# Moving two products of a recurrent layer (sines and cosines with the bases of keys and of queries) from VectorE to GpSimd, between two small powers

## The chip, the cores and the metric

The kernel runs on one core of one Trainium2 chip. The metric is the device time of one launch in microseconds. The kernel before has a median of 464.62 us over three runs (462.94 to 464.74).

Engines are named as the profile names them: PE is TensorE, DVE is VectorE, ACT is ScalarE, POOL is GpSimd, SP is SyncE, whose queue issues all transfers.

## The reference

The input is 16 sequences of 512 tokens with 128 features, in float32. Each token is normalised; then a block `s` and a gate `g` are computed of it, and the result is `x + s * g`:

```python
x = L0_attn_x
xn = _layernorm(x, axis=-1)
s = _L0_attn_ref(xn, ...)
g = _silu(_L0_ffn_ref(xn, L0_ffn_weight_q, L0_ffn_weight_scale, L0_ffn_bias))
x = x + s * g
```

`_L0_ffn_ref` is a quantised 128x128 product. `_L0_attn_ref` is a recurrent mixer and a gated feed-forward, with an RMS norm ahead of each. The mixer is this, with `B`, `C`, `dt` and `u` from a projection and a convolution over four tokens:

```python
def step(carry, inp):
    w, ys = carry
    dt_t, B_t, C_t, u_t = inp
    S = 1.0 / (1.0 + dt_t[:, :, None] ** 2 * A[None])
    ...
    w = Sb * (w - dtb * Ab * ys + dtb * Bu)
    ys = ys + dtb * w
    o = jnp.einsum('bhdn,bn->bhd', ys, C_t)
    return ((w, ys), o)
...
h = x + _mixer(_rmsnorm(x, norm1_w), ...)
hn = _rmsnorm(h, norm2_w)
ffn = jax.nn.silu(hn @ gate_w.T) * (hn @ up_w.T) @ down_w.T
return h + ffn
```

Each step turns the pair (w, ys) by an angle and shrinks it. So the kernel writes the scan as products of matrices over chunks of 128 tokens: keys and queries are a base (decay, `dt`, `B` or `C`) times the sine or the cosine of the angle summed up to that token.

## The kernel before

The 16 sequences are taken in eight pairs (`PAIRS`), 1,024 tokens each. Every engine runs its own list of instructions, written out by hand as a function `stage(k, par)` that is called for k from -1 to 7, and the engines meet at semaphores (`wait_ge`, `then_inc`). Stage k works on three pairs at once: it finishes pair k (scores, state, outputs, `h`, feed-forward, store), prepares the mixer of pair n = k + 1 (angles, keys, queries, projections, convolution), and normalises pair k + 2. Stage -1 only prepares; stage 7 only finishes. The seven stages 0 to 6 do both. Nothing is planned by a scheduler: an engine does its instructions in the order in which they are written, and what waits holds up all behind it on that engine.

What the change touches lies in the middle of a stage.

- `h` of pair k is added up on DVE for the first and then the second sequence (L1127, `add_mixer`). ACT squares it and sums over the features (L784, `squares`, eight instructions, four for each sequence, with a load of the table of functions between the two groups). POOL takes the power -1/2 of four numbers per partition (L319, `factors_of_h`). DVE multiplies `h` by the result into `hn` (L1145, `rms_normalise_h`); PE transposes it (L547), and ACT copies the transpose (L788). The gate and up projections follow on PE (L532), with a silu on ACT (L970).
- Keys and queries of pair n. DVE makes the bases `kb` (L1238, L1228) and `qm` (L1241); ACT makes the sine, the cosine and its negative in `trig` (L884, L888, L889). The products are `keys` (L1234, `kk`) and `queries` (L1247, `qq`): each multiplies two rows of 512 out of `trig` with one base, 1,024 results per partition. SP then moves them to another layout with four transfers each (L258), which POOL awaits in L359 (`ke`) and L364 (`q0`). PE needs `ke` at L454, and the rest at the scores L467.

POOL's part of the stage, with n = k + 1:

```python
if has_cur(k):
    for b in range(BP):
        factors_of_h(k, b)
if has_next(k):
    ...
    pool.wait_ge(rt_in, LANES_IN * (n + 1))
    pool.wait_ge(kc_in, LANES_IN * (n + 1))
```

and DVE's:

```python
rms_normalise_h(k, 0)
if has_norm(k):
    shift_of_tokens(k + 2)
keys()
rms_normalise_h(k, 1)
queries()
convolve(n, nxt, 0, W1)
feed(0)
```

Behind that DVE does three taps of the convolution (L1080), a product of the feed-forward (L1187), and, for pair k + 2, `rms_normalise` (L1051), which waits for ACT's normalised tokens (L896).

Of the kernel before, what the change touches and what calls it, by code (L numbers as in the profile page):

```python
# [18 lines left out]
ALU = mybir.AluOpType  # L19
# [7 lines left out]
P = 128  # L27
NB, SEQ = 16, 512
BP = 2
# [40 lines left out]
def build(nc, x, w_in, w_rep, w_gu, w_out, w_down, w_q, cols, rows, out):  # L70
# [3 lines left out]
    with ExitStack() as ctx:  # L74
# [210 lines left out]
        def _(pool):  # L285
# [28 lines left out]
            def factors_of_h(k, b):  # L314


                js = slice(CB * b, CB * b + CB)
                pool.wait_ge(h_sq, NT * k + CB * b + CB)
                TT(hst[:, 1, js], hst[:, 0, js], mhalf[:, js], ALU.pow).then_inc(h_rstd, 1)  # L319
# [4 lines left out]
            def stage(k, par):  # L324
# [23 lines left out]
                        norm_factors(k + 2)  # L348

                if has_cur(k):  # L350
                    for b in range(BP):
                        factors_of_h(k, b)
                if has_next(k):
                    blocks = "p c (k t) -> p c k t"
                    pool.wait_ge(rt_in, LANES_IN * (n + 1))
# [663 lines left out]
        def _(dve):  # L1019
# [157 lines left out]
            def stage(k, par):  # L1177
# [49 lines left out]
                    dve.wait_ge(rep_mm, 2 * n + 2)  # L1227
                    V.tensor_tensor(halves(kb[:]), halves(kb[:]), spread(WB, 0), ALU.mult).then_inc(k_b, 1)  # L1228

                def keys():  # L1230
                    dve.wait_ge(k_b, n + 1)
                    dve.wait_ge(cos_ready, n + 1)
                    reused(dve, kc_in, LANES_IN * n)
                    V.tensor_tensor(kk[:], trig[:, 0:2, 0:SEQ], kb[:].unsqueeze(1).broadcast_to([P, 2, SEQ]), ALU.mult).then_inc(k_parts, 1)  # L1234

                def key_steps():
                    dve.wait_ge(own_exp, n + 1)
                    V.scalar_tensor_tensor(kb[:], ekq[:, 0].rearrange(flat), BIG, dt[:], ALU.min, ALU.mult).then_inc(k_dt, 1)  # L1238

                def query_base(WB):  # L1240
                    V.scalar_tensor_tensor(halves(qm[:]), halves(ekq[:, 1].rearrange(flat)), BIG, spread(WB, 1), ALU.min, ALU.mult).then_inc(q_c, 1)  # L1241

                def queries():
                    dve.wait_ge(q_c, n + 1)
                    dve.wait_ge(ncos_ready, n + 1)
                    reused(dve, qf_in, LANES_IN * n)
                    V.tensor_tensor(qq[:], trig[:, 0::2, 1:], qm[:].unsqueeze(1).broadcast_to([P, 2, SEQ]), ALU.mult).then_inc(q_parts, 1)  # L1247

                if not cur:
                    quantise(0, 0)  # L1250
                    front(0)
                    token_stats(1)
                    steps(0)
                    scale_later_weights()
                    round_quantised(0)
                    sum_decays()
                    half_angles()
                    convolve(0, 0, 0, W1)
                    shift_of_tokens(1)
                    normalise_bc()  # L1260
                    key_steps()
                    angles()
                    angle_fractions()
                    dve.wait_ge(frac, 1)
                    V.scalar_tensor_tensor(rk[:], th[:], -1.0, th[:], ALU.mult, ALU.max).then_inc(fabs, 1)
                    key_base(W0)
                    query_base(W0)
                    keys()
                    queries()
                    rms_normalise(1, 1)  # L1270
                    convolve(0, 0, 1, W2)
                    front(1)
                    token_scales(1, 1)
                    token_stats(2)
                    quantise(1, 1)
                    mask_scores(0, 0, 0)
                    steps(1)
                    round_quantised(1)
                    return
# [44 lines left out]
                rms_normalise_h(k, 0)  # L1324
                if has_norm(k):
                    shift_of_tokens(k + 2)
                keys()
                rms_normalise_h(k, 1)
                queries()
                convolve(n, nxt, 0, W1)  # L1330
                feed(0)
                if has_norm(k):
# [75 lines left out]
```

## Time and profile before

| what | value |
|---|---|
| median of three runs | 464.62 us |
| the profiled execution, its own time | 462.95 us |
| its span in the trace | 461.2 us |
| PE busy | 404.0 us (88%) |
| DVE busy | 385.8 us (84%) |
| ACT busy | 324.4 us (70%) |
| POOL busy | 253.5 us (55%) |

The span is that of the instructions; the 1.75 us between span and time lie around it. Busy shares are means over stages and do not say what a change is worth. In a row of the timeline the first number is the start in us from the span's start, the second the duration; a bracket at the end tells how long the engine stood idle before it and what released it.

### The profile page before, as it was taken

Reading aid. Unit: us, or ns where it says so; the run is one execution under the profiler, and the core shown is the slowest. Engines: PE = TensorE matmul, PEld = TensorE weight load, DVE = VectorE, ACT = ScalarE, POOL = GpSimd, SP = SyncE. Lnnn points to the kernel's source line nnn. Section 1 sums busy time; section 2 is a strip of 40 time slices with the busy share of each in tenths; the row PEclk is TensorE's granted clock in tenths of the full one; section 3 lists DMA queues with packets and bytes.
Section 4 is the critical chain, followed back from the end, with each engine's and each line's share of the span. In section 5 each row is a group of like instructions: output and inputs, shape, how many; then the busy total and the mean of one; then the engine's idle time right before and its main releaser. Section 6 shows DMA issues by size and latency. Waiting matters only on the chain.

```text
span 461.2 us, 12033 instructions
## 1 busy us (share of the span) xinstructions
PE 404.0 (88%) x4982; PEld 258.9 (56%) x4982; DVE 385.8 (84%) x604; ACT 324.4 (70%) x621; POOL 253.5 (55%) x221
## 2 busy tenths in 40 slices
PE   8724899989998989998999989998998998889876
PEld 3211475468644875467734874377644864377535
DVE  6888898899989998899979998899979898616433
ACT  2498887877689668877689668977689758620530
POOL 5152564756748484847739483848657523742260
PEclk9856899999999999999999999999999999989989
DMA  5104300502041031403041022303040123003001
GB/s 174 46 9 101 84 9 15 126 2 82 22 92 45 6 100 36 102 2 92 13 92 45 24 81 55 85 1 94 10 91 2 50 56 87 5 1 94 1 0 46
DMA packets 34118, 24.01 MB, mean 52 GB/s; under 512 B 4624, under 2 KB 29584, under 8 KB 34064
## 3 DMA queue, kind: packets, MB, share of 16 engines
q1 hardware_dynamic: 34064, 23.25, 19.2%
q8 instruction: 39, 0.64, 0.6%
q14 instruction: 15, 0.12, 0.1%
HBM read 9.87 MB, written 4.19 MB: 31 GB/s over the span
## 4 chain that ended last, share of the span: by engine, by line
DVE 45%; PE 19%; ACT 18%; issue 12%; POOL 3%; SPq 1%; DMA 1%; DVEq 0%; ACTq 0%; POOLq 0%
PE W L532 5%; PE W L555 4%; DVE gs L1091 4%; ACT xn L896 4%; DVE u L1109 3%; DVE u L1080 3%; DVE xscl L1057 3%; DVE xr L1051 3%; DVE bst L1026 2%; ACT hnx L784 2%; DVE th L1210 2%; DVE u L1119 2%; DVE bc L1169 2%; DVE big L1193 2%; DVE ff L1187 2%
## 5 line engine op out<-in xcount | busy, mean ns | idle before, releaser
L532 PE MATMUL W<-hnT,wgu 128*128 128x512 f32 (+1 forms) x192 | 90.9, 612 | 2.3 <-ACT hnT L788 1.4
L1080 DVE SCALAR_TENSOR_TENSOR u<-W,col,u 128x1018 f32<-128x1018 f32 (+2 forms) x48 | 61.3, 1276 | 5.0 <-ACT u L825 4.0
L532 PEld LDWEIGHTS W<-hnT,wgu 128*128 128x128 f32 (+1 forms) x192 | 32.9, 184 | 42.5 <-issue 33.3
L405 PE MATMUL W<-xrT,win 128*128 128x512 f32 x96 | 47.9, 624 | 4.2 <-DVE qm L1241 4.2
L555 PEld LDWEIGHTS W<-wd,ff 128*128 128x128 f32 (+1 forms) x384 | 44.0, 191 | 8.3 <-issue 6.6
L555 PE MATMUL W<-wd,ff 128*128 128x128 f32 (+1 forms) x384 | 46.8, 279 | 1.4 <-ACT uT L778 1.3
L319 POOL TENSOR_TENSOR hst<-hst,mhalf 128x4 f32<-128x4 f32 x16 | 17.6, 1098 | 54.6 <-ACT hnx L784 54.6
L393 POOL TENSOR_TENSOR g<-g,hx 128x512 f32<-128x512 f32 x14 | 16.6, 1183 | 46.7 <-DVE hx L1133 46.7
L1091 DVE TENSOR_TENSOR gs<-W,row 128x1024 f32<-128x1024 f32 x32 | 38.8, 1211 | 3.9 <-PE W L467 3.9
L495 PE MATMUL W<-gs,uT 128*64 128x128 f32 x512 | 35.3, 279 | 5.8 <-DVE u L1109 5.7
L970 ACT ACTIVATE sg<-W 128x1024 f32<-128x1024 f32 (+1 forms) x24 | 24.4, 1018 | 20.2 <-PE W L532 14.9
L359 POOL TENSOR_TENSOR ke<-kc,rt 128x1024 f32<-128x1024 f32 x8 | 15.8, 1970 | 37.6 <-issue 24.3
L467 PE MATMUL W<-qcb,kc 32*32 32x96 f32 (+3 forms) x2048 | 34.0, 235 | 0.0
L1187 DVE TENSOR_TENSOR ff<-sg,W 128x1024 f32<-128x1024 f32 (+1 forms) x23 | 27.8, 1209 | 6.5 <-PE W L532 6.5
L495 PEld LDWEIGHTS W<-gs,uT 128*64 128x64 f32 x512 | 27.4, 136 | 10.4 <-DVE u L1109 7.7
L467 PEld LDWEIGHTS W<-qcb,kc 32*32 32x32 f32 x2048 | 28.3, 104 | 6.2 <-issue 5.1
L405 PEld LDWEIGHTS W<-xrT,win 128*128 128x128 f32 x96 | 17.5, 197 | 25.2 <-issue 20.2
L369 POOL TENSOR_TENSOR qcb<-q,rt 128x768 f32<-128x768 f32 (+2 forms) x24 | 30.5, 1298 | 0.6
L1051 DVE TENSOR_TENSOR xr<-xn,st 128x1024 f32<-128x1024 f32 x8 | 16.0, 1996 | 11.2 <-ACT xn L896 10.7
L377 POOL TENSOR_TENSOR g<-g,row 128x1024 f32<-128x1024 f32 x8 | 18.9, 2362 | 9.9 <-ACT g L796 9.9
L784 ACT ACTIVATE hnx<-hx 128x129 f32<-128x129 f32 x64 | 19.0, 299 | 7.2 <-DVE hx L1127 7.2
L449 PE MATMUL W<-row,u 128*128 128x128 f32 x128 | 17.3, 294 | 6.4 <-ACT u L901 6.4
(165 smaller groups left out, 1001.3 us busy)
## 6 DMA issues: line engine op xcount, KB each, us to landing
xa<-in_x SPq DMA_DIRECT2D x8, 512.0 KB, 4.0
kc<-kk SPq DMA_DIRECT2D x32, 128.0 KB, 2.4
qf<-qq SPq DMA_DIRECT2D x32, 128.0 KB, 2.4
xf<-in_x SPq DMA_DIRECT2D x8, 512.0 KB, 5.4
out<-res SPq DMA_DIRECT2D x16, 256.0 KB, 2.9
rt<-rx SPq DMA_DIRECT2D x32, 24.0 KB, 1.8
row<-in_rows SPq DMA_DIRECT2D x1, 384.0 KB, 4.0
wgu<-in_w_gu SPq DMA_DIRECT2D x1, 352.0 KB, 3.5
```

The costliest lines, as they stand in the source:

```text
L369: TT(qc[:, :, i, SUB * (i + 1):].rearrange(blocks, t=SUB), q0b[:, :, i + 1:, :], later.unsqueeze(3).broadcast_to([P, NT, NSUB - 1 - i, SUB ...
L405: return mm(W[:, SEQ * b:SEQ * b + SEQ], w, xrT[:, par, b, TAPS - 1:], start=True, stop=True)
L467: last[e] = mm(W[s0:s0 + SUB, SEQ * e + P * j + s0:SEQ * e + P * j + P], kc[r, CB * b + j, s0:s0 + SUB], qc[r, CB * b + j, i, s0:], start= ...
L495: i_ = mm(W0[DH * e:DH * e + DH, SEQ * c_ + P * j:SEQ * c_ + P * j + P], uT[:, CB * b + j, DH * hh:DH * hh + DH], gs[:, hh, P * j:P * j + ...
L532: return mm(W[0:w, SEQ * b:SEQ * b + SEQ], wgu[:, which, P * f:P * f + w], hnT[:, SEQ * b:SEQ * b + SEQ], start=True, stop=True)
L555: i_ = mm(W0[:, P * j:P * j + P], ff[0:w, f, P * j:P * j + P], wd[0:w, f, :], start=(f == 0), stop=(f == 2))
L784: A(hnx[:, j, :], hx[:, j, :], ACT.Square, accum_out=hst[:, 0, j:j + 1]).then_inc(h_sq, 1)
L970: A(sg[0:w, :], (W0 if has_n or f == 0 else W2)[0:w, :], ACT.Silu).then_inc(gsilu, 1)
L1051: V.tensor_tensor(xr[:], xn[:, par], st[:, 4, :].unsqueeze(2).broadcast_to([P, NT, P]), ALU.mult).then_inc(xr_ready, 1)
L1080: V.scalar_tensor_tensor(uv, W[:].rearrange("p (b t) -> p b t", b=BP)[:, :, 0:SEQ - sh], c(C_CW + TAPS * c_ + i), uv, ALU.mult, ALU.add).t ...
L1091: V.tensor_tensor(gs[:, 2 * c_:2 * c_ + 2, :].rearrange("p e (c t) -> p (e c) t", t=P), chunks((W1, W2)[c_][:]), mask2, ALU.mult).then_inc ...
L1187: V.tensor_tensor(ff[0:w, f, :], sg[0:w, :], W[0:w, :], ALU.mult).then_inc(ff_ready, 1)
```

## The change

The products `kk` and `qq` leave DVE. POOL computes them with the same operands: `kk` between its two powers for `h`, `qq` behind the second one. In stage -1, where there are no powers, POOL computes both one after the other. Two waits are added on DVE, so that the bases of the next stage aren't written before POOL has read those of this one.

```diff
--- before.py
+++ after.py
@@ -348,8 +348,20 @@
                         norm_factors(k + 2)
 
                 if has_cur(k):
-                    for b in range(BP):
-                        factors_of_h(k, b)
+                    factors_of_h(k, 0)
+                if has_next(k):
+
+                    pool.wait_ge(k_b, n + 1)
+                    pool.wait_ge(cos_ready, n + 1)
+                    reused(pool, kc_in, LANES_IN * n)
+                    TT(kk[:], trig[:, 0:2, 0:SEQ], kb[:].unsqueeze(1).broadcast_to([P, 2, SEQ]), ALU.mult).then_inc(k_parts, 1)
+                if has_cur(k):
+                    factors_of_h(k, 1)
+                if has_next(k):
+                    pool.wait_ge(q_c, n + 1)
+                    pool.wait_ge(ncos_ready, n + 1)
+                    reused(pool, qf_in, LANES_IN * n)
+                    TT(qq[:], trig[:, 0::2, 1:], qm[:].unsqueeze(1).broadcast_to([P, 2, SEQ]), ALU.mult).then_inc(q_parts, 1)
                 if has_next(k):
                     blocks = "p c (k t) -> p c k t"
                     pool.wait_ge(rt_in, LANES_IN * (n + 1))
@@ -1227,24 +1239,14 @@
                     dve.wait_ge(rep_mm, 2 * n + 2)
                     V.tensor_tensor(halves(kb[:]), halves(kb[:]), spread(WB, 0), ALU.mult).then_inc(k_b, 1)
 
-                def keys():
-                    dve.wait_ge(k_b, n + 1)
-                    dve.wait_ge(cos_ready, n + 1)
-                    reused(dve, kc_in, LANES_IN * n)
-                    V.tensor_tensor(kk[:], trig[:, 0:2, 0:SEQ], kb[:].unsqueeze(1).broadcast_to([P, 2, SEQ]), ALU.mult).then_inc(k_parts, 1)
-
                 def key_steps():
                     dve.wait_ge(own_exp, n + 1)
+                    reused(dve, k_parts, n)
                     V.scalar_tensor_tensor(kb[:], ekq[:, 0].rearrange(flat), BIG, dt[:], ALU.min, ALU.mult).then_inc(k_dt, 1)
 
                 def query_base(WB):
+                    reused(dve, q_parts, n)
                     V.scalar_tensor_tensor(halves(qm[:]), halves(ekq[:, 1].rearrange(flat)), BIG, spread(WB, 1), ALU.min, ALU.mult).then_inc(q_c, 1)
-
-                def queries():
-                    dve.wait_ge(q_c, n + 1)
-                    dve.wait_ge(ncos_ready, n + 1)
-                    reused(dve, qf_in, LANES_IN * n)
-                    V.tensor_tensor(qq[:], trig[:, 0::2, 1:], qm[:].unsqueeze(1).broadcast_to([P, 2, SEQ]), ALU.mult).then_inc(q_parts, 1)
 
                 if not cur:
                     quantise(0, 0)
@@ -1265,8 +1267,6 @@
                     V.scalar_tensor_tensor(rk[:], th[:], -1.0, th[:], ALU.mult, ALU.max).then_inc(fabs, 1)
                     key_base(W0)
                     query_base(W0)
-                    keys()
-                    queries()
                     rms_normalise(1, 1)
                     convolve(0, 0, 1, W2)
                     front(1)
@@ -1324,9 +1324,7 @@
                 rms_normalise_h(k, 0)
                 if has_norm(k):
                     shift_of_tokens(k + 2)
-                keys()
                 rms_normalise_h(k, 1)
-                queries()
                 convolve(n, nxt, 0, W1)
                 feed(0)
                 if has_norm(k):
```

On POOL in one of the stages 0 to 6 (kernel before: L319 is the power of `h`, L359 makes `ke`, L364 begins the queries in place):

```order
L312 TENSOR_TENSOR st<-st,mhalf 128x8 [waits r1_t]
L319 TENSOR_TENSOR hst<-hst,mhalf 128x4 [waits h_sq] x2
L359 TENSOR_TENSOR ke<-kc,rt 128x1024 [waits keT_mm,kc_in,rt_in]
L364 TENSOR_TENSOR q<-qf,rt 128x1024 [waits o_mm,qf_in]
L369 TENSOR_TENSOR qcb<-q,rt 128x8x96 [waits g_mm,qa_ready]
```

The same place on POOL in the changed kernel, where L357 and L364 are the products:

```order
L312 TENSOR_TENSOR st<-st,mhalf 128x8 [waits r1_t]
L319 TENSOR_TENSOR hst<-hst,mhalf 128x4 [waits h_sq]
L357 TENSOR_TENSOR kk<-trig,kb 128x1024 [waits kc_in,cos_ready,k_b]
L319 TENSOR_TENSOR hst<-hst,mhalf 128x4 [waits h_sq]
L364 TENSOR_TENSOR qq<-trig,qm 128x1024 [waits qf_in,ncos_ready,q_c]
L371 TENSOR_TENSOR ke<-kc,rt 128x1024 [waits keT_mm,kc_in,rt_in]
L376 TENSOR_TENSOR q<-qf,rt 128x1024 [waits o_mm,qf_in]
```

The power of the second sequence now stands behind a product of 1,024 elements.

On DVE in the same stage, the kernel before (L1145 is `rms_normalise_h`, L1080 a tap of the convolution):

```order
L1127 TENSOR_TENSOR hx<-W,xn 128x4x128 [waits out_mm]
L1145 TENSOR_TENSOR hnx<-hx,hst 128x4x128 [waits h_rstd]
L1045 SCALAR_TENSOR_TENSOR st<-mv,st 128x8 [waits xn_ready,rstd]
L1234 TENSOR_TENSOR kk<-trig,kb 128x1024 [waits kc_in,cos_ready,k_b]
L1145 TENSOR_TENSOR hnx<-hx,hst 128x4x128 [waits h_rstd]
L1247 TENSOR_TENSOR qq<-trig,qm 128x1024 [waits qf_in,ncos_ready,q_c]
L1080 SCALAR_TENSOR_TENSOR u<-W,col,u 128x2x509 [waits u_tap]
```

and the changed kernel, where the same functions stand on lines 12 higher:

```order
L1139 TENSOR_TENSOR hx<-W,xn 128x4x128 [waits out_mm]
L1157 TENSOR_TENSOR hnx<-hx,hst 128x4x128 [waits h_rstd]
L1057 SCALAR_TENSOR_TENSOR st<-mv,st 128x8 [waits xn_ready,rstd]
L1157 TENSOR_TENSOR hnx<-hx,hst 128x4x128 [waits h_rstd]
L1092 SCALAR_TENSOR_TENSOR u<-W,col,u 128x2x509 [waits u_tap]
```

Both products are gone; PE, ACT and SP have the instructions that they had.

## Rows read from the trace of the kernel before

**Rows 1.** Chain that ended last, in the stage from 208 to 259 us (start, us, what).
```profile
233.54 0.70 DVE hnx L1145
...
234.94 1.83 PE W L532 x4
...
244.01 0.03 DVE u L1080
```

**Rows 2.** Timeline of DVE, the same stage, and the next stage's first L1145.
```profile
230.73 0.69 DVE L1145 TENSOR_TENSOR hnx<-hx,hst 128x512 f32<-128x512 f32 x1 [0.20 <-POOL hst L319]
...
231.42 1.22 DVE L1234 TENSOR_TENSOR kk<-trig,kb 128x1024 f32<-128x1024 f32 x1
233.54 0.69 DVE L1145 TENSOR_TENSOR hnx<-hx,hst 128x512 f32<-128x512 f32 x1 [0.90 <-POOL hst L319]
234.15 1.22 DVE L1247 TENSOR_TENSOR qq<-trig,qm 128x1024 f32<-128x1024 f32 x1
235.28 3.90 DVE L1080 SCALAR_TENSOR_TENSOR u<-W,col,u 128x1018 f32<-128x1018 f32 x3
...
241.88 2.01 DVE L1051 TENSOR_TENSOR xr<-xn,st 128x1024 f32<-128x1024 f32 x1 [1.56 <-ACT xn L896]
...
281.95 0.69 DVE L1145 TENSOR_TENSOR hnx<-hx,hst 128x512 f32<-128x512 f32 x1 [0.20 <-POOL hst L319]
```

**Rows 3.** Timeline of POOL, the same stage.
```profile
229.69 1.01 POOL L319 TENSOR_TENSOR hst<-hst,mhalf 128x4 f32<-128x4 f32 x1 [2.74 <-ACT hnx L784]
232.29 1.22 POOL L319 TENSOR_TENSOR hst<-hst,mhalf 128x4 f32<-128x4 f32 x1 [1.59 <-ACT hnx L784]
236.94 1.97 POOL L359 TENSOR_TENSOR ke<-kc,rt 128x1024 f32<-128x1024 f32 x1 [3.43 <-issue]
```

**Rows 4.** Timeline of ACT: the last sum of squares of `h` in that stage.
```profile
232.02 0.19 ACT L784 ACTIVATION_READ_ACCUMULATOR hnx<-hx 128x1 f32 x1
```

**Rows 5.** Timeline of PE, the same stage.
```profile
231.57 0.63 PE L547 MATMUL W<-row,hnx 128*128 128x128 f32 x4
...
232.90 1.02 PE L597 MATMUL Y<-xrT,win 128*128 128x512 f32 x2
234.28 0.66 PE L547 MATMUL W<-row,hnx 128*128 128x128 f32 x4 [0.36 <-DVE hnx L1145]
234.78 3.69 PE L532 MATMUL W<-hnT,wgu 128*128 128x512 f32 x8
...
248.69 0.52 PE L454 MATMUL Y<-row,ke 128*128 128x128 f32 x3 [0.26 <-ACT g L796]
```

**Rows 6.** Groups of instructions on POOL: line, names, count, busy us, mean ns.
```profile
L377 POOL TENSOR_TENSOR g<-g,row 128x1024 f32<-128x1024 f32 x8 | 18.9, 2362 | 9.9 <-ACT g L796 9.9
L359 POOL TENSOR_TENSOR ke<-kc,rt 128x1024 f32<-128x1024 f32 x8 | 15.8, 1970 | 37.6 <-issue 24.3 <-DMA kc<-kk 13.3
```

**Rows 7.** Timeline of POOL in stage 7, behind its second power.
```profile
436.28 1.01 POOL L319 TENSOR_TENSOR hst<-hst,mhalf 128x4 f32<-128x4 f32 x1 [5.03 <-ACT hnx L784]
437.30 2.34 POOL L377 TENSOR_TENSOR g<-g,row 128x1024 f32<-128x1024 f32 x1
```

**Rows 8.** Timeline of DVE in stage 7.
```profile
437.31 2.87 DVE L1145 TENSOR_TENSOR hnx<-hx,hst 128x512 f32<-128x512 f32 x1 [2.85 <-POOL hst L319]
```

**Rows 9.** Line L303 of POOL, a power of eight numbers: ns min/median/max.
```profile
L303 POOL TENSOR_TENSOR st<-st,mhalf x8: 1663/3088/3097, 7.6 to 322.2; 128x8 f32<-128x8 f32 x8
```

**Rows 10.** Timeline of POOL and DVE where such a power took 3.09 us.
```profile
168.39 3.09 POOL L303 TENSOR_TENSOR st<-st,mhalf 128x8 f32<-128x8 f32 x1
...
168.44 1.28 DVE L1119 TENSOR_TENSOR u<-u,sz 128x512 f32<-128x512 f32 x2
```

**Rows 11.** Windows of stage 7: busy us by engine, then the granted clock of PE.
```profile
438.00:442.00 4.00, 1.07 (x5) 0.84 (x6) 2.19 (x1) 1.12 (x2) 3.92 (x2) 0.96 0.00 0
442.00:446.00 4.00, 4.00 (x7) 1.46 (x7) 0.70 (x1) 1.97 (x2) 0.70 (x2) 0.61 0.00 0
```

**Rows 12.** Timeline of PE in stage 7, the gate and up projections.
```profile
441.58 9.78 PE L532 MATMUL W<-hnT,wgu 128*128 128x512 f32 x18 [0.69 <-ACT hnT L788]
```

## The prediction

> **What bounds the kernel now.** The groups by busy time name PE (88%) and DVE (84%), but a mean over stages doesn't say what an instruction is worth, so I read the chain that ended last, in one of the stages 0 to 6 (one stage takes 51.2 us: the first L1145 of this one starts at 230.73, that of the next at 281.95 [rows 2]). It goes through the second `rms_normalise_h`: DVE's L1145 at 233.54, then PE's transposes, PE's first gate projection, later ACT's last tap, and back to DVE at 244.01 [rows 1]. Next the timelines around it. DVE waits twice for a power of POOL, 0.20 and 0.90 us, and later 1.56 us for ACT's normalised tokens (L1051) [rows 2]. POOL is idle ahead of both powers, 2.74 and 1.59 us, waiting for ACT's squares, and then 3.43 us ahead of `ke` [rows 3]. ACT has the second squares at 232.21 [rows 4]. PE starts the second transposes 0.04 us after DVE's `hn`, idle for 0.36 us before [rows 5]. So what counts in this part is one time: when the second L1145 ends, now 234.24. The product `kk` stands on DVE in a wait for POOL's second power; `qq` stands behind L1145, and behind it DVE comes to a wait for ACT anyway [rows 2].
>
> **Removed from DVE.** Two products of 1.22 us in each of the seven stages, and two in stage -1. `kk` fills 231.42 to 232.64, while DVE would wait for the power (ending 233.51) anyway: worth nothing. `qq` lets the convolution start 1.13 us earlier than now, counted from the end of L1145 (234.15 to 235.28). The work behind it, taps and a product of the feed-forward, ends in a wait of 1.56 us for ACT: with `qq` gone this wait is longer, and nothing comes sooner. Its cover is ACT's chain, which hangs on L1145 through PE. If that cover were gone, 1.13 us a stage would be won; that is the rival of a gain below.
>
> **Added on POOL: its duration.** No row shows POOL multiplying `trig`. The nearest from above: L377, 1,024 elements with two full streams of 1,024, 2.36 us. From below: L359, 1,024 elements whose second operand is one number per 32 elements, 1.97 us [rows 6]. The products read two full streams, so I take 2.36 and keep 1.97 for the range.
>
> The Trainium skill (GPSIMD Engine Reference, section 2.1) gives about 2.5 cycles an element as the floor of a two-input operation on this engine, at the 1.2 GHz of its section 1. That makes an estimate of 2.13 us; L377 is above it, L359 below it, so what the operand is decides, and by the page the sum would be some 3 us smaller.
>
> **Added: the queue on POOL.** The first power ends at 230.70. `k_b`, `cos_ready` and the freed target are long there (the bases were made on DVE before L1127), so `kk` starts at once and ends at 230.71 + 2.36 = 233.07. The second power, which could start at 232.21, is behind it.
>
> **Added: the collision.** DVE's first L1145 is released by the same power as `kk`. Both its inputs lie in SBUF (`hx`, `hst`), and POOL reads SBUF too. The trace of before shows this very meeting once: in stage 7, POOL's second power ends and L377 follows at 437.30; DVE's L1145 starts at 437.31 and takes 2.87 us, not 0.69: it ends 0.54 us after L377 ends [rows 7, 8, 2]. So L1145 stands still until POOL's instruction is done. The changed kernel makes that meeting twice in each of seven stages: power, then at once a long POOL product against the L1145 that the power released.
>
> Step by step, in the times of this stage:
> - First L1145: 230.73 + 2.87 = 233.60 (now 231.42). PE has nothing to put in its place: it starts the transposes at 231.57 now, so it idles for some 2.1 us, until 233.65. Its projections L597 behind them (the last ends at 233.92 now) then end at about 236.0, still ahead of the second `hn`: the first delay costs nothing by itself.
> - Second power: POOL is free at 233.07, but DVE's L1145 now has the shared path until 233.60. The like of it is in the trace: the power at 232.29, next to `kk` on DVE until 232.64, took 1.22 us and ended 0.87 us behind it [rows 2, 3]. So 233.60 + 0.87 = 234.47; bounds 234.08 (no hold) and 234.61 (a full power of 1.01 after it).
> - Second L1145: 234.50 + 2.87 = 237.37, held up by `qq`. Now it ends at 234.24: **3.13 us later**. With the other bounds 2.7 to 3.3.
>
> From there the delay goes through. PE's transposes follow within 0.04 us, its gate projection waits for them, ACT's silu for that, and so on back to DVE at 244.01; the chain shows no slack there [rows 1, 5]. PE's idle time of 0.36 is kept. DVE's own work between starts at 237.3 (now 235.28), ends near 242.5, and ACT's tokens come at 241.84 + 3.13 = 244.97: covered. Seven stages: 7 x 3.13 = **21.9 us**.
>
> Also moved, at no cost: `kk` is finished at 233.07 instead of 232.64 and `qq` at 236.85 instead of 235.37, so SP's transfers and POOL's `ke` come 0.4 to 1.5 us later; `ke` would end at about 239.4, and PE asks for it at 248.69 [rows 3, 5]. Should that cover go, 1.5 us would. The waits added on DVE (`k_parts`, `q_parts` of the stage before) are met most of a stage ahead. Stage -1: two products in a row on POOL, at most 2 x (2.36 - 1.22) = 2.3 us once, at least 0; I take 0, as the tokens from ACT are what DVE awaits there as well. Stage 7 is unchanged.
>
> **The sum.** The profiled execution took 462.95 us (span 461.2): 462.95 + 21.9 = 484.9. The median of the runs lies 1.7 us above it; I name 485.5. About 0.5% (2.3 us) is what a measurement can tell from no change.
>
> **Where a rule bears on it.** In stage 7 POOL was first by 0.01 us and DVE held [rows 7, 8]. Elsewhere it went the other way: the power L303, 1.66 us at its shortest, started at 168.39, DVE's pair of L1119 at 168.44, and POOL's took 3.09 us while DVE's pair took 1.28 [rows 9, 10]. So the one that starts first by the profile isn't always the one that goes first.
>
> The Trainium skill (SBUF — State Buffer, "Who interferes with whom") says that a DVE instruction with two SBUF inputs and a GpSimd instruction that reads SBUF can't run together, and that the one that is issued first goes through and the other fully blocks. By that rule alone both L1145 block, and it speaks against this change: 484.9. The power L303 doesn't follow it to the hundredth [rows 10].
>
> **The rivals.**
> - *DVE gets in first.* As with L303 [rows 10]. If only the second L1145 escapes, it ends at 234.50 + 0.69 = 235.19, 0.95 late. If both do, `kk` ends at 231.42 + 2.3 = 233.7, the power at 234.75, L1145 at 235.4, 1.2 late. 7 x 0.95 to 7 x 1.2: 6.7 to 8.4 us, 469.7 to 471.3. Against it: there POOL's instruction reads 16 numbers only and DVE came with instructions back to back; here DVE is woken by a semaphore, as in stage 7 [rows 7, 8]. If only the first escapes, the second ends at 234.75 + 2.87 = 237.6, which is the forecast again (486). Chance 0.16.
> - *PE's clock falls as well.* In the new idle times of PE (about 2.1 and 1.4 us) lies a risk: in stage 7 PE was busy for 1.07 of 4 us, and in the next 4 us the granted clock was 0.61, between the levels of 2.4 and 1.2 GHz [rows 11]. There 18 instructions of L532 took 9.78 us [rows 12]; at the rate of 8 in 3.69 [rows 5] they take 8.3. So 1.5 us a stage: 484.9 + 10.5 = 495.4. Against it: more work surrounds the gaps here. Chance 0.08.
> - *No collision, only the queue.* L1145 takes 0.69 in spite of POOL. The second power starts at 233.07 (or 232.68 by the short product) and not at 232.29, ends at 234.08, L1145 at 234.8: 0.4 to 0.6 us a stage, 465.6 to 467.1. The 2.87 us of stage 7 speak against it [rows 8]. Chance 0.07, a third of it within 0.5%.
> - *Faster: DVE is the bound, and `qq` was on its path.* If POOL's product fits into its idle time ahead of the second power (1.59 us, the point from which this decides) and L1145 isn't held, the convolution starts 1.13 us earlier and, were ACT's wait of 1.56 no cover, 7 x 1.13 = 7.9 us are won: 455.0. For it: DVE's 84%. Against it: even the shortest row of 1,024 elements is 1.97 us, and the chain goes through PE and ACT. Chance 0.03.
>
> **How the numbers follow.** Forecast 0.66, rivals 0.16, 0.08, 0.07, 0.03. The range takes in the forecast with its bounds (2.7 to 3.3 a stage: 481.9 to 487.7, and the 2.3 us of stage -1) and the first rival: 469.5 to 490, which leaves 0.18 out. Faster: 0.03. Same: 0.02. Slower: 0.66 + 0.16 + 0.08 + 0.05 = 0.95.
>
> **What would show it.** In the profile after: the products on POOL (L357, L364) at 2.3 to 2.4 us; the moved L1145 (now L1157) at about 2.9 us in 14 of 16 cases or more; POOL's second power about 2.2 us later within a stage; stages of 54.3 us instead of 51.2; PE idle ahead of both transposes, some 2 and 1.5 us; DVE's wait ahead of `rms_normalise` longer than 1.56. L1157 at 0.69 with the powers late would mean the first or the third rival; `W<-hnT,wgu` with a mean well above the present one, or a granted clock below 1.00 in stages 0 to 6, the second. Stages of less than 51.2 us would make the prediction wrong altogether.

## The result

The changed kernel takes 487.41 us (median of 5 runs, 485.94 to 491.9); the kernel before took 463.46 beside it (median of 5, 461.99 to 464.74). The ratio is **1.054 (95% interval 1.050 to 1.058): slower.** The forecast was 485.5 in a range of 469.5 to 490.0. The profiled execution is one of the two longest of the five, 491.7 us with a span of 489.9, so 28.7 us above the profiled one of before. Ratios here and below leave out single executions that took over 1.5% longer than the fastest of the same kernel (two of powers first, one each of queries only and of both runs of behind h, one of before), while medians hold them all.

### The profile page after: what moved, and what is told of

It reads as the page before. It is cut to its first block, busy times and chain, and to the rows that moved or that the text cites. A ratio compares the mean times of both kernels' runs of the same rounds, so it can differ in the third digit from the quotient of the medians.

```text
span 489.9 us, 12040 instructions
## 1 busy us (share of the span) xinstructions
PE 416.4 (85%) x4982; PEld 267.7 (55%) x4982; DVE 394.5 (81%) x588; ACT 325.3 (66%) x621; POOL 287.0 (59%) x237
## 4 chain that ended last, share of the span: by engine, by line
DVE 28%; PE 19%; issue 17%; POOL 17%; ACT 15%; DMA 1%; SPq 1%; DVEq 0%; POOLq 0%; ACTq 0%
PE W L544 5%; DVE hnx L1157 5%; ACT xn L908 4%; PE W L567 4%; POOL st L303 4%; DVE xscl L1069 3%; POOL st L312 3%; DVE big L1205 2%; DVE bst L1038 2%; POOL ekq L335 2%; DVE bc L1181 2%; ACT u L837 2%; DVE ff L1199 2%; ACT sg L982 2%; POOL hst L319 2%
## 5 line engine op out<-in xcount | busy, mean ns | idle before, releaser
L319 POOL TENSOR_TENSOR hst<-hst,mhalf 128x4 f32<-128x4 f32 x16 | 19.3, 1206 | 53.1 <-ACT hnx L796 53.1
L567 PEld LDWEIGHTS W<-wd,ff 128*128 128x128 f32 (+1 forms) x384 | 45.8, 197 | 8.3 <-issue 6.6
L1157 DVE TENSOR_TENSOR hnx<-hx,hst 128x512 f32<-128x512 f32 x16 | 42.0, 2622 | 10.1 <-POOL hst L319 10.1
L567 PE MATMUL W<-wd,ff 128*128 128x128 f32 (+1 forms) x384 | 48.6, 285 | 1.4 <-ACT uT L790 1.3
L507 PE MATMUL W<-gs,uT 128*64 128x128 f32 x512 | 37.9, 291 | 5.0 <-DVE u L1121 4.0
L1199 DVE TENSOR_TENSOR ff<-sg,W 128x1024 f32<-128x1024 f32 (+1 forms) x23 | 27.9, 1214 | 11.2 <-PE W L544 11.2
L479 PE MATMUL W<-qcb,kc 32*32 32x32 f32 (+3 forms) x2048 | 35.9, 241 | 0.2 <-ACT uT L790 0.2
L507 PEld LDWEIGHTS W<-gs,uT 128*64 128x64 f32 x512 | 29.4, 143 | 10.3 <-DVE u L1121 6.3
L559 PE MATMUL W<-row,hnx 128*128 128x128 f32 x56 | 10.1, 310 | 18.6 <-DVE hnx L1157 18.6
L1063 DVE TENSOR_TENSOR xr<-xn,st 128x1024 f32<-128x1024 f32 x8 | 11.9, 1483 | 17.0 <-ACT xn L908 16.5
L559 PEld LDWEIGHTS W<-row,hnx 128*128 128x128 f32 x56 | 6.9, 154 | 31.1 <-issue 21.6
```

What stands on the lines that cost most here:

```text
L479: last[e] = mm(W[s0:s0 + SUB, SEQ * e + P * j + s0:SEQ * e + P * j + P], kc[r, CB * b + j, s0:s0 + SUB], qc[r, CB * b + j, i, s0:], start= ...
L507: i_ = mm(W0[DH * e:DH * e + DH, SEQ * c_ + P * j:SEQ * c_ + P * j + P], uT[:, CB * b + j, DH * hh:DH * hh + DH], gs[:, hh, P * j:P * j + ...
L567: i_ = mm(W0[:, P * j:P * j + P], ff[0:w, f, P * j:P * j + P], wd[0:w, f, :], start=(f == 0), stop=(f == 2))
L1157: V.tensor_tensor(hn[:, cc], h[:, cc], hst[:, 1, cc].unsqueeze(2).broadcast_to([P, CB, P]), ALU.mult).then_inc(hn_ready, 1)
L1199: V.tensor_tensor(ff[0:w, f, :], sg[0:w, :], W[0:w, :], ALU.mult).then_inc(ff_ready, 1)
```

## The profile after

The page of the changed kernel: busy time by engine, then one of its groups (out<-in, count | busy us, mean ns | idle time before them and its releaser).

```profile
PE 416.4 (85%) x4982; PEld 267.7 (55%) x4982; DVE 394.5 (81%) x588; ACT 325.3 (66%) x621; POOL 287.0 (59%) x237
...
L1157 DVE TENSOR_TENSOR hnx<-hx,hst 128x512 f32<-128x512 f32 x16 | 42.0, 2622 | 10.1 <-POOL hst L319 10.1
```

A mean of 2,622 ns for L1157 shows the hold in one row: a product of 512 elements takes 0.69 us where it isn't held [rows 2]. Next DVE's timeline in one stage, with the next stage's first L1157 as the last row.

```profile
245.52 2.82 DVE L1157 TENSOR_TENSOR hnx<-hx,hst 128x512 f32<-128x512 f32 x1 [0.20 <-POOL hst L319]
...
249.24 2.66 DVE L1157 TENSOR_TENSOR hnx<-hx,hst 128x512 f32<-128x512 f32 x1 [0.82 <-POOL hst L319]
251.82 3.90 DVE L1092 SCALAR_TENSOR_TENSOR u<-W,col,u 128x1018 f32<-128x1018 f32 x3
256.52 1.22 DVE L1199 TENSOR_TENSOR ff<-sg,W 128x1024 f32<-128x1024 f32 x1 [0.80 <-PE W L544]
259.90 1.28 DVE L1063 TENSOR_TENSOR xr<-xn,st 128x1024 f32<-128x1024 f32 x1 [2.15 <-ACT xn L908]
...
299.98 2.83 DVE L1157 TENSOR_TENSOR hnx<-hx,hst 128x512 f32<-128x512 f32 x1 [0.20 <-POOL hst L319]
```

And POOL's, the same stage:

```profile
244.48 1.01 POOL L319 TENSOR_TENSOR hst<-hst,mhalf 128x4 f32<-128x4 f32 x1 [3.01 <-ACT hnx L796]
245.46 2.34 POOL L357 TENSOR_TENSOR kk<-trig,kb 128x1024 f32<-128x1024 f32 x1
247.76 1.45 POOL L319 TENSOR_TENSOR hst<-hst,mhalf 128x4 f32<-128x4 f32 x1
249.18 2.17 POOL L364 TENSOR_TENSOR qq<-trig,qm 128x1024 f32<-128x1024 f32 x1
```

Each L1157 here starts 0.06 us behind a product on POOL that the same power let go, and ends 0.54 us (248.34 against 247.80) and 0.55 us (251.90 against 251.35) behind it. All fourteen of stages 0 to 6 read alike, 2.82 or 2.83 us beside `kk` and 2.66 beside `qq`. From the start of the first L1157 to the end of the second it is 6.38 us; before it was 3.50 (230.73 to 234.23 [rows 2]). I call this stretch the gap. It grew by 2.88 us. DVE's wait for ACT at L1063 (1.56 before [rows 2]) is now 2.15: the 1.22 us of `qq` that DVE was relieved of went into waits, here and at L1199 (0.80, where before it waited for nothing). L1063 itself takes 1.28 us where L1051 took 2.01: before, POOL's L364 ran from 240.89 to 242.80, and L1051, started at 241.88, ended 1.09 us behind it (its shortest case is 1.23 us in all). So the change also undid a meeting of that kind, and the time that this freed was waited away too.

PE in the same stage:

```profile
248.49 1.05 PE L559 MATMUL W<-row,hnx 128*128 128x128 f32 x4 [2.17 <-DVE hnx L1157]
249.34 1.92 PE L609 MATMUL X<-xrT,win 128*128 128x512 f32 x2
251.04 1.48 PE L609 MATMUL Y<-xrT,win 128*128 128x512 f32 x2
252.36 0.60 PE L559 MATMUL W<-row,hnx 128*128 128x128 f32 x4
252.79 3.69 PE L544 MATMUL W<-hnT,wgu 128*128 128x512 f32 x8
```

and in stage 0:

```profile
85.16 0.63 PE L559 MATMUL W<-row,hnx 128*128 128x128 f32 x4 [2.17 <-DVE hnx L1157]
85.62 1.02 PE L609 MATMUL X<-xrT,win 128*128 128x512 f32 x2
86.49 1.02 PE L609 MATMUL Y<-xrT,win 128*128 128x512 f32 x2
88.62 0.66 PE L559 MATMUL W<-row,hnx 128*128 128x128 f32 x4 [1.12 <-DVE hnx L1157]
```

The idle time of 2.17 us ahead is the same. In stage 0 the transposes behind it run at the upper level, and PE waits again, 1.12 us, for the second L1157. In the other the same instructions take 1.5 to 1.9 times as long, and the second wait is gone. The chain that ended last shows what that means (start, us, what, in the stage of the DVE rows above):

```profile
245.52 2.83 DVE hnx L1157
248.36 0.14 issue
248.49 1.05 PE W L559 x4
249.54 1.71 PE X L609 x2
251.25 1.27 PE Y L609 x2
...
252.96 1.83 PE W L544 x4
```

It goes through the **first** L1157 and PE's own work, no longer through the second [rows 1]. The clock (the number after the five engines' busy times) in that stretch:

```profile
244.00:248.00 4.00, 2.32 (x10) 1.01 (x8) 3.45 (x3) 3.97 (x14) 3.52 (x3) 1.00 0.00 0
248.00:252.00 4.00, 3.51 (x8) 1.94 (x9) 3.18 (x4) 1.60 (x3) 3.35 (x2) 0.57 0.58 131
```

A granted clock of 0.57 lies between the levels of 1.2 and 2.4 GHz, near the lower, in 4 us that begin in PE's idle time; in the next 4 us it is 1.00 again.

Where the 28.7 us went, from the starts of the first L1157 of each stage (76.8 in stage 0 before, 82.2 after): 5.4 ahead of stage 0; 19.0 in stages 0 to 5, whose lengths are 53.90 to 54.65 where they were 50.74 to 51.33; 4.35 in stage 6 (51.94, was 47.59); the last stage is as long as it was. The gap alone, 7 x 2.88, is 20.2. Of the remaining 8.5 us, 5.4 lie ahead of stage 0, about 1.5 in stage 6, and about 1.7 in stages 0 to 5; they are taken up below.

## The experiments

Each was timed beside the kernel before, whose medians were 465.07 us (write only, keys only, queries only, powers first), 464.55 (first stage only, later stages only, the first behind h, scales first) and 464.83 (behind each, behind h again, both). The table gives the median, the ratio with its interval, and from the trace the gap and the lengths of stages 0 to 4 (first product to first product).

| kernel | median us | ratio (95%) | gap | stages |
|---|---|---|---|---|
| before | 463.46 | | 3.50 | 51.2 to 51.3 |
| the change | 487.41 | 1.054 (1.050 to 1.058) | 6.38 | 54.3 to 54.7 |
| write only | 468.52 | 1.007 (1.004 to 1.010) | 3.93 | 51.8 to 52.0 |
| keys only | 486.31 | 1.047 (1.042 to 1.052) | 4.41 | 52.8 to 54.9 |
| queries only | 482.84 | 1.038 (1.032 to 1.044) | 5.46 | 53.5 to 55.2 |
| powers first | 486.06 | 1.037 (1.028 to 1.045) | 5.42 | 54.6 to 54.8 |
| first stage only | 465.07 | 1.002 (0.999 to 1.005) | 3.50 | 51.2 to 51.4 |
| later stages only | 485.52 | 1.044 (1.037 to 1.050) | 6.39 | 54.4 to 54.5 |
| behind each | 473.56 | 1.019 (1.015 to 1.024) | 4.81 | 52.5 to 53.2 |
| behind h | 459.90 | 0.987 (0.981 to 0.992) | 3.28 | 50.6 to 51.3 |
| behind h, again | 461.32 | 0.992 (0.990 to 0.995) | 3.28 | 50.4 to 51.3 |
| scales first | 463.94 | 0.997 (0.993 to 1.000) | 3.49 | 50.6 to 51.7 |
| both | 459.84 | 0.991 (0.988 to 0.994) | 3.28 | 50.5 to 51.1 |

The profiled executions of powers first, queries only and the first behind h are each the longest of their kernel, so their stage lengths are at the upper end, and I use these traces for single stages, not for sums.

**Write only.** Is it POOL's reading that holds DVE, or only its queue? Against the change, POOL writes for about as long, and reads nothing; the keys and queries that the rest uses are then constants. `kk` and `qq` lie in one tile `kq` here, and two waits on POOL keep the writes in order (not shown):

```diff
-                    TT(kk[:], trig[:, 0:2, 0:SEQ], kb[:].unsqueeze(1).broadcast_to([P, 2, SEQ]), ALU.mult).then_inc(k_parts, 1)
+                    nc.gpsimd.memset(kq[:, 0:2660], 0.001).then_inc(k_parts, 1)
...
-                    TT(qq[:], trig[:, 0::2, 1:], qm[:].unsqueeze(1).broadcast_to([P, 2, SEQ]), ALU.mult).then_inc(q_parts, 1)
+                    nc.gpsimd.memset(kq[:, 1024:], 0.001).then_inc(q_parts, 1)
```

> The changed kernel, with both products left out: in their places in POOL's list stand memsets of about the same duration (some 2.3 and 2.0 us), which write SBUF and read nothing; the keys and queries that the rest uses are constants. Queue and readers stay as in the changed kernel, only POOL's reading of SBUF is gone. Measure: from the start of a stage's first hn product on DVE to the end of its second (3.50 us before, 6.38 after the change). Theory collision: no hn product is held (0.69 us each), only the second power is late; 4.1 us, +0.6 a stage, in all some 4 us above before (about 468, more if the clock falls in the first stages). Rival queue (what costs is that POOL is busy and its results are late, whatever it reads): 6.4 us and about 487 again.

POOL, then DVE, in one stage of it (L1160 is the product for `hnx` here):

```profile
233.20 1.01 POOL L320 TENSOR_TENSOR hst<-hst,mhalf 128x4 f32<-128x4 f32 x1 [2.74 <-ACT hnx L799]
234.15 2.31 POOL L359 MEMSET kq<- 128x2660 f32 x1
236.43 1.01 POOL L320 TENSOR_TENSOR hst<-hst,mhalf 128x4 f32<-128x4 f32 x1
237.39 1.96 POOL L367 MEMSET kq<- 128x2232 f32 x1
```

```profile
234.24 0.69 DVE L1160 TENSOR_TENSOR hnx<-hx,hst 128x512 f32<-128x512 f32 x1 [0.20 <-POOL hst L320]
...
237.47 0.69 DVE L1160 TENSOR_TENSOR hnx<-hx,hst 128x512 f32<-128x512 f32 x1 [2.46 <-POOL hst L320]
```

The same two places on POOL for 2.31 and 1.96 us, and both products on DVE take 0.69. The Trainium skill (SBUF — State Buffer, "Who interferes with whom") says that a DVE instruction with two SBUF inputs contends with a GpSimd instruction that reads SBUF and not with one that only writes it; the trace agrees, 0.69 us here against 2.82 and 2.66. What is left is the queue, the second power some 0.4 us late: the gap is 3.93, and a stage costs some 0.5 us. So of the change's 2.88 us in the gap 0.43 is queue, and 2.45 comes with the reading: the holds of both L1157, and of the power between them (1.45 us there, 1.01 here).

**Keys only, queries only, powers first.** Each keeps a part of the move. Keys only: `qq` is back on DVE.

```diff
-                    TT(qq[:], trig[:, 0::2, 1:], qm[:].unsqueeze(1).broadcast_to([P, 2, SEQ]), ALU.mult).then_inc(q_parts, 1)
...
+                    V.tensor_tensor(qq[:], trig[:, 0::2, 1:], qm[:].unsqueeze(1).broadcast_to([P, 2, SEQ]), ALU.mult).then_inc(q_parts, 1)
```

> Only kk on POOL, between the powers as in the change; qq back on DVE. Theory collision: the first hn product held (2.8 us), the second power late, the second hn product free: 4.5 us, +1.0 a stage, about 470 to 471 (up to 5 more by the clock). If the first hold cost its whole 2.1 us, it were +2.1 a stage, 478.

Queries only: the like for `kk`, which is back on DVE between its two products for `hnx`; POOL has both powers and then `qq`.

> Only qq on POOL, behind the second power; kk back on DVE between the hn products. Theory collision: only the second hn product is held, by qq (2.17 us): 5.5 us, +2.0 a stage, about 477. Together with the keys alone this gives back the +2.9 of the whole change. Rival queue: nothing is late, 3.5 us, as before.

Powers first: both products stay on POOL, behind both powers.

```diff
                     factors_of_h(k, 0)
+                    factors_of_h(k, 1)
...
-                if has_cur(k):
-                    factors_of_h(k, 1)
```

> Both powers first on POOL, then kk, then qq. No power is late any more, but the second hn product still meets kk. Theory collision: the first hn product takes 0.69, the second about 2.87; 5.5 us from the first start to the second end, +2.0 a stage, 13.7 in all: about 477, up to 5 more if the clock falls in the first stages. Rival queue: 3.3 us, no change against before.

The gaps add up: keys only +0.91, queries only +1.96, the change +2.88. The total times don't: 4.7% and 3.8%, where the whole costs 5.4%. All three came out above the figure expected of them, keys only by 15 us. Keys only shows why. PE in one of its stages, and in the next (L554 are the transposes, L604 the projections, L539 gate and up):

```profile
245.26 1.09 PE L554 MATMUL W<-row,hnx 128*128 128x128 f32 x4 [2.17 <-DVE hnx L1152]
246.14 1.92 PE L604 MATMUL X<-xrT,win 128*128 128x512 f32 x2
247.85 1.44 PE L604 MATMUL Y<-xrT,win 128*128 128x512 f32 x2
249.13 0.60 PE L554 MATMUL W<-row,hnx 128*128 128x128 f32 x4
249.56 3.69 PE L539 MATMUL W<-hnT,wgu 128*128 128x512 f32 x8
```

```profile
300.13 0.63 PE L554 MATMUL W<-row,hnx 128*128 128x128 f32 x4 [2.17 <-DVE hnx L1152]
...
302.32 0.60 PE L554 MATMUL W<-row,hnx 128*128 128x128 f32 x4
302.75 3.69 PE L539 MATMUL W<-hnT,wgu 128*128 128x512 f32 x8
```

The second L1152 isn't held here and ends early enough that PE has no wait ahead of its second transposes: **PE's queue behind the first hold** sets the time. At the full clock gate and up start 5.6 us behind the first L1152 instead of 4.05 (234.78 - 230.73 [rows 5, 2]), and such stages are 52.8 to 53.1, 1.5 to 1.8 us longer, though the gap grew by 0.91 only. In the stages where the clock fell behind the wait of 2.17 us the gate starts at 249.56, 7.27 behind the first L1152 at 242.29, and those stages are 54.4 and 54.9: 3.0 and 3.7 us longer. So the first hold is not free when it stands alone. It isn't all of the loss either: of the 22.3 us that the profiled execution lies above before's, 12.9 are in stages 0 to 5, 5.3 ahead of stage 0, and 4.3 in stage 6, at a granted clock of 0.90.

In queries only and in powers first PE's wait lies ahead of the second transposes instead, right before gate and up (2.33 and 2.29 us). In queries only the clock then fell in five of stages 0 to 5: these eight matmuls take 4.70 us instead of 3.69 and the transposes 1.12 instead of 0.66. Hence 1.96 us of gap became 3.4 to 4.0 of stage, and 2.2 in the one stage where the clock stayed up (53.45). This is its longest execution, 488.04 us at a mean granted clock of 0.940; the others took 480.39 to 483.88 at 0.950 to 0.955 and have no trace, so how often the clock fell in them isn't shown. A hold of a given length costs by what PE has behind it, and at which clock that runs. One thing is the same in all three: every L1157 that met a product of POOL was held, seven times in seven in each.

**First stage only, later stages only.** The profiled execution of the change was 5.4 us late before stage 0 began. Is that the two products in stage -1? The products go to POOL in stage -1 alone, or in stages 0 to 6 alone; elsewhere they are DVE's, as before.

```diff
-                if has_next(k):
+                if not has_cur(k):
```

> The products on POOL in stage -1 alone; in stages 0 to 6 they stay on DVE as before. Clock theory: between stage -1 and stage 0 PE waits longer than in the kernel before (2.6 us, not 1.7) and runs at the lower clock after it, so stage 0 reaches its first hn product about 5 us later (82 us from the start, not 76.8), and all later stages take 51.3 us: about 469 to 470. Rival (the first stage's loss comes out of what the later stages do): as before, 464 to 465.

```diff
-                if has_next(k):
+                if has_cur(k) and has_next(k):
```

> The counterpart: the change in stages 0 to 6, stage -1 as before. If the parts are independent: first hn product of stage 0 at 76.8, stages of 54.3 to 54.5 us, about 5 us less than the changed kernel: 481 to 483. If the clock falls somewhere else in its place, no gain against the changed kernel (486 to 487).

First stage only can't be told from before; the 5 us expected of it didn't come. Later stages only has the loss: its trace starts stage 0 at 76.86 us, as before, and its profiled 483.42 lies 20.5 above before's 462.95. The windows ahead of stage 0, of before, of the change and of the first run of behind h, whose stage -1 is as before:

```profile
58.00:70.00 12.00, 11.50 (x307) 9.74 (x311) 11.77 (x19) 9.44 (x15) 8.25 (x10) 1.00 0.05 11
```

```profile
58.00:70.00 12.00, 11.53 (x219) 9.00 (x219) 7.62 (x12) 5.97 (x10) 7.58 (x12) 0.50 0.01 1
```

```profile
58.00:70.00 12.00, 11.49 (x227) 8.91 (x229) 8.59 (x14) 6.63 (x12) 7.58 (x12) 0.57 0.01 3
```

PE is as busy in all three, but at 0.50 and 0.57 of the clock it gets through 219 and 227 matmuls instead of 307. The low clock comes with stage -1 on DVE too, so most of the 5.4 us goes with the execution; what brings it on stays open. A small part can be the products': stage 0 starts at 76.8 to 81.4 us in the six traces with both of them on DVE in stage -1, and at 78.9 to 82.2 in the seven with POOL's write or product there. By the times of first stage only it is 0.7 us (-0.6 to 2.2).

**Behind each.** If only the meeting hurts, POOL in the change's own order, but waiting until DVE has finished, should lose the queue alone. Against the change:

```diff
+                    if has_cur(k):
+                        pool.wait_ge(hn_ready, 2 * k + 1)
...
+                    if has_cur(k):
+                        pool.wait_ge(hn_ready, 2 * k + 2)
```

> The change as it is, with two waits more on POOL: kk starts only when DVE has done the first hn product, qq only when it has done the second. The order on POOL stays (power, kk, power, qq), so the second power is still late, but POOL reads only behind each hn product. Collision theory: both hn products 0.69; kk to about 233.8 in the times of the stage shown, the second power to 234.8, 4.8 us from the first start to the second end: 1.3 us a stage, 8 to 9 us in all, about 472 to 474, plus what the clock takes. This is the price that the prediction gave to DVE getting in first. If the two holds don't matter, it is as the changed kernel, 486 to 487.

POOL in one stage of it (L1160 is again the product for `hnx`):

```profile
235.95 1.01 POOL L319 TENSOR_TENSOR hst<-hst,mhalf 128x4 f32<-128x4 f32 x1 [2.73 <-ACT hnx L799]
237.76 2.35 POOL L358 TENSOR_TENSOR kk<-trig,kb 128x1024 f32<-128x1024 f32 x1 [0.80 <-DVE hnx L1160]
240.07 1.01 POOL L319 TENSOR_TENSOR hst<-hst,mhalf 128x4 f32<-128x4 f32 x1
241.88 2.18 POOL L367 TENSOR_TENSOR qq<-trig,qm 128x1024 f32<-128x1024 f32 x1 [0.81 <-DVE hnx L1160]
```

Both L1160 take 0.69. The second power ends 1.3 us later in the stage than before, the gap is 4.81 instead of 6.38, and the ratio 1.019 instead of 1.054. This kernel leaves nothing out and has POOL doing the same products in the same order, so keeping the two from meeting gives back two thirds of the change's loss; the third that stays goes with `kk`, and POOL's wait for DVE, ahead of the second power.

**Behind h.** Then put both behind the second product for `hnx`, where nobody is waiting on POOL. Stage -1 stays on DVE. Against the change, `factors_of_h(k, 1)` moves up as in powers first, and:

```diff
-                if has_next(k):
+                if has_cur(k) and has_next(k):
+                    pool.wait_ge(hn_ready, 2 * k + 2)
```

> In stages 0 to 6 both products on POOL, but behind a wait for DVE's second hn product (hn_ready), so that neither meets it and no power is late; stage -1 as before. Collision theory: both hn products 0.69, the second power without kk of DVE beside it (1.0 instead of 1.2), 3.3 us instead of 3.5 from the first start to the second end: the time of before or up to 1.5 us less, 463 to 465. If what costs is that the keys and queries are late (they come some 2 to 4 us later than in the changed kernel), it is slower, over 470.

The four runs spread from 458.72 to 466.28, so I ran it again, beside a version with one more edit.

> The kernel with both products behind the second hn product, once more with more rounds, as its gain is near what can be told: 0.987 of before the first time. Expected if it was no chance: stages of 50.6 to 51.1 us against 51.3, so 3 to 5 us less than before over seven stages and the earlier second power, ratio 0.987 to 0.995. If it was chance: within 0.3% of before.

DVE, then POOL, in one stage of the second run (L1156 is the product for `hnx`):

```profile
231.07 0.69 DVE L1156 TENSOR_TENSOR hnx<-hx,hst 128x512 f32<-128x512 f32 x1 [0.20 <-POOL hst L319]
...
233.67 0.69 DVE L1156 TENSOR_TENSOR hnx<-hx,hst 128x512 f32<-128x512 f32 x1 [1.83 <-POOL hst L319]
```

```profile
232.63 1.01 POOL L319 TENSOR_TENSOR hst<-hst,mhalf 128x4 f32<-128x4 f32 x1 [1.59 <-ACT hnx L795]
234.44 2.37 POOL L359 TENSOR_TENSOR kk<-trig,kb 128x1024 f32<-128x1024 f32 x1 [0.81 <-DVE hnx L1156]
236.75 2.19 POOL L363 TENSOR_TENSOR qq<-trig,qm 128x1024 f32<-128x1024 f32 x1
```

The power is 1.01 us now, not 1.22 [rows 3], since no `kk` on DVE runs beside it: the gap is 3.28, 0.22 less than before. `kk` and `qq` are done 3.8 and 3.2 us later in the stage than before, and no stage is longer for it. The ratio is 0.992 (0.990 to 0.995), **faster than both kernels**, though by less than 1% against before: 3.5 us in the medians; 7 x 0.22 is 1.5 of these, and the rest isn't traced to a row.

**Scales first, and both.** The trace of before shows such a meeting at another place: DVE's small instruction for the scales of the tokens, L1057, 128x8, takes 2.25 us at the median beside POOL's second product for `g`, L379. Against before, POOL waits for it ahead of L379; "both" is this edit on behind h.

```diff
+                    if has_norm(k):
+                        pool.wait_ge(xscale, k + 3)
```

> The kernel before with one wait more on POOL: the second of its two large products for g (L379) starts only when DVE has the scales of the tokens (xscl). In the kernel before the scale of eight numbers (L1057) takes 2.25 us, because it meets L379, and 0.17 alone. If the same collision is what it costs: 0.17, and since DVE bounds that part, 1 to 2 us less in each of six stages: 451 to 458. If PE or ACT bound there, no gain (464 to 465).

> Products behind the second hn product, and the second large product for g behind the scales (the last two experiments of the second call together). Each removes a collision on DVE's side; they lie 15 us apart in a stage. If they add up: about 0.3% less than the first of them alone, 457 to 459. If PE bounds by then, no more than the first alone (458 to 460).

In scales first the line is down to 0.17 us in all eight, but the 1 to 2 us a stage expected of it didn't come: 0.997 (0.993 to 1.000). In "both" the edit did not do what it was for: with `kk` and `qq` late on POOL, the first product for `g` meets the line instead, and it takes 1.67 to 1.75 us in five stages. So its 0.991 (0.988 to 0.994), which can't be told from behind h alone, says nothing on the two together. In scales first DVE arrives earlier and then waits for PE, 0.22 and 0.97 us at two instructions of L1093, of which this is the second:

```profile
263.86 1.22 DVE L1093 TENSOR_TENSOR gs<-W,row 128x1024 f32<-128x1024 f32 x1 [0.97 <-PE W L469]
```

A hold of about the same length, off the path: worth at most 0.7%, and perhaps nothing. This instruction reads one tensor only; what exposes it to POOL wasn't tried.

## Why the prediction came out as it did

- **DVE's load wasn't the point.** `kk` and `qq` were priced at nothing on DVE. They left it, its wait for ACT grew from 1.56 to 2.15 us, and nothing came sooner. Behind h bears it out: there 7 x 2 x 1.22 = 17.1 us are off DVE too, and the time is only 3.5 us shorter.
- **The meeting decides, and POOL is first.** Predicted from a single row of stage 7 [rows 8]; in the change it came fourteen times in fourteen, and 21 times in 21 in the three partial versions. Write only shows that POOL's reading is the cause, behind each that its timing is. The rival in which DVE gets in first is out where a power on POOL releases both sides; the rival with the queue alone is out as well, with a queue of 0.4 us a stage.
- **The size.** Forecast 3.13 us for the second L1157, measured 2.88. POOL's duration was too large for `qq` (2.17 us, not 2.36; `kk` has 2.34), so the holds were 2.82 and 2.66 instead of 2.87. The second power ended 0.87 us behind the first hold (247.76 + 1.45 = 249.21 against 248.34), as taken from [rows 2, 3]. L377 was the right neighbour for `kk`. The estimate from the Trainium skill (GPSIMD Engine Reference, section 2.1), 2.13 us, is near `qq` and 0.2 short for `kk`.
- **The step that failed: "the first delay costs nothing by itself".** It took PE's work behind the first transposes at its old length and as ending ahead of the second product. That holds in the change at the full clock, where PE waits once more, 1.12 us. Keys only shows what lies under it: 1.5 to 1.8 us a stage at the full clock, set by PE's queue behind the first hold, and 3.0 to 3.7 where the clock fell. In the change this is hidden beneath the second hold, save at the lower clock, where the chain goes through it. In the trace of later stages only that is the case in all of stages 0 to 5: PE never waits for the second L1157, and gate and up start 7.28 to 7.29 us behind the first one (in stage 2 at 193.07, behind 185.78), 3.2 later than before. The stages are 3.13 to 3.22 us longer, at a mean granted clock of 0.97 (the row below is stage 2). So the path that the prediction priced at nothing set these stages. The sum came out near because the second hold covers nearly all of the first one's price, and that these stages grew by the 3.13 us of the forecast is luck: 2.88 of it is the second hold's delay, and some 0.3 more the first hold's path at the lower clock.

```profile
185.78:240.24 54.46, 49.07 (x621) 31.84 (x620) 48.90 (x72) 40.49 (x79) 37.13 (x29) 0.97 0.20 52
```

- **PE's clock.** Set out as a rival with 1.5 us a stage, instead of the forecast; it came alongside it. In stages 3 to 5 of the change the mean clock was 0.97, with the fall behind its first wait. Gate and up start 7.27 us behind the first L1157 there and 6.93 in stage 0: 0.34 us a stage is the clock's price at this place. The lengths of stages 3 and 4 (54.46 and 54.45) are 3.2 us above before's, and that start is 3.2 later. Those of stages 0 to 2, at 1.00, are 54.28 to 54.65, 3.0 to 3.3 above, where that start is 2.88 later; what adds 0.1 to 0.45 us there stays open. A price near 1.5 us is there in the traces of queries only and powers first, where the wait stands right ahead of gate and up. So the rival's price holds for another place of the same wait.
- **The sum.** 484.9 and the 1.7 us by which the median lies above the profiled execution make 486.6; why 485.5 was named instead isn't said, and 1.1 us is missing in it. 7 x 3.13 = 21.9 stands against 21.0 us in the medians of later stages only (20.5 in its profiled execution), and against 24.0 in those of the change. The change's five runs go from 485.94 at a granted clock of 0.951 to 491.9 at 0.930, and stretches like the one ahead of stage 0 are in it. Stage 6 is 4.35 us longer in the profiled execution, of which the gap is 2.98. The rest goes with the granted clock: at 1.00 this stage takes 48.93 us in later stages only and 45.90 in first stage only, 3.03 apart, while it takes 51.94 at 0.90 in the change and 47.59 at 0.96 in before. What brings the clock down there stays open.
- **Stage -1 and the transfers** were taken as free: 0.7 us (-0.6 to 2.2) for the first, inside the bounds of 0 and 2.3, and in behind h products that end 3 to 4 us later cost nothing.

## What to carry to other kernels

An engine's idle time isn't free room if its instruction reads where a waiting engine reads: before work goes from DVE to POOL, look for the DVE instruction with two SBUF inputs that POOL's preceding instruction releases, since here each such one stood still until POOL was done, 49 times in 49 with later stages only counted in. Keep the move and let POOL wait for that DVE instruction: with stage -1 left on DVE in both, the products of stages 0 to 6 were 4.4% slower in front of it and 0.8% faster behind it. And price a hold by what the next engine has queued behind it: 0.9 us of gap cost 1.5 to 1.8 us a stage, or 3.0 to 3.7, by PE's queue and clock.

## What the runs showed of the hardware that wasn't expected

- Two products on POOL of the same size and kind differ steadily: 2.34 us for `kk` and 2.17 for `qq` in the changed kernel (8 each, within 0.01). They read different slices of `trig`; which property of them counts wasn't tried.
- A wait of PE of about 2.2 us is followed by a lower clock in some stages and not in others: in keys only 0.66 for 4 us in one stage and 1.00 in the next, behind the same wait of 2.17:

```profile
244.00:248.00 4.00, 2.74 (x7) 1.74 (x8) 3.18 (x5) 2.37 (x3) 1.98 (x2) 0.66 0.53 119
298.00:302.00 4.00, 1.87 (x8) 1.18 (x9) 3.18 (x4) 2.93 (x8) 2.85 (x2) 1.00 0.32 74
```

- The power of four numbers, 1.01 us alone, takes 1.45 us when it starts 0.58 us before a released product of DVE ends, and 1.22 when it starts 0.35 us before `kk` on DVE ends [rows 3, 2]: the hold works in both directions.
